# A sparse-attention search on one Trainium2 core: the exp-side score matmul moved ahead of the threshold matmul, the dropped keys' diagonal added last

### What does this kernel compute?

```python
scores = jnp.einsum('bhqd,bhkd->bhqk', Q, K) / np.sqrt(d)      # d = 8, 16 heads, batch 8, s = 512
k_keep = int(s * (1.0 - SPARSITY))                             # 51
vals, idx = jax.lax.top_k(scores, k_keep)
...
sparse = jnp.zeros((n, s), scores.dtype).at[rows, idx.reshape(n, k_keep)].set(vals.reshape(n, k_keep)).reshape(b, H, s, s)
attn = jax.nn.softmax(sparse, axis=-1)
out = jnp.einsum('bhqk,bhkd->bhqd', attn, V)
```

### Which lines change?

In each slot the exp-side matmul of tile k-1, with its wait for the exponential that frees its buffer, is issued ahead of the threshold matmul of tile k, and opens the accumulation in `h_p`. The diagonal matmul stays where it was, behind the threshold matmul (and in slot 13 behind the extra score matmuls), and now closes the accumulation. Nothing else is changed; the number of matmuls is the same.

```diff
+                        back, k = late(s)
+                        if keys(g, back):
+                            q = (r - back) % 2
+                            ch, i = k // QUAD, k % QUAD
+                            at = slice(ch * P, (ch + 1) * P)
+                            wait(pe, s_exp, TILES * (g - back) + k - 1)
+                            pe.matmul(h_p[:, k % 2, :], stack_k[rows_of(i, STAT), q, SIDE_EXP, i // 2, at],
+                                      stack_q[rows_of(i, STAT), q, i // 2, :], start=True, stop=False)
                         back, k = unit(s)
                         if keys(g, back):
                             q = (r - back) % 2
...
                             q = (r - back) % 2
                             ch, i = k // QUAD, k % QUAD
                             at = slice(ch * P, (ch + 1) * P)
-                            wait(pe, s_exp, TILES * (g - back) + k - 1)
                             wait(pe, s_mk, TILES * (g - back) + k + 1)
-                            pe.matmul(h_p[:, k % 2, :], neg_i[:, :], drop[:, ch % 2, i, :], start=True, stop=False)
-                            pe.matmul(h_p[:, k % 2, :], stack_k[rows_of(i, STAT), q, SIDE_EXP, i // 2, at],
-                                      stack_q[rows_of(i, STAT), q, i // 2, :], start=False, stop=True).then_inc(s_hp, 1)
+                            pe.matmul(h_p[:, k % 2, :], neg_i[:, :], drop[:, ch % 2, i, :], start=False, stop=True).then_inc(s_hp, 1)
```

### Where does the old version spend its time?

How to read it: one execution, slowest core, us unless ns; L and a number is a source line. 1 busy time by engine, 2 the same in 40 slices (tenths; PEclk the granted TensorE clock), 3 DMA queues, 4 the chain that set the end, 5 groups by cost and what they waited for, 6 DMA issues and landing times. The chain is left out here.

```text
span 3359.8 us, 65843 instructions
## 1 busy us (share of the span) xinstructions
PE 2679.4 (80%) x16015; PEld 1057.0 (31%) x16015; DVE 2283.5 (68%) x4828; ACT 2144.0 (64%) x4878; POOL 1172.7 (35%) x2719
## 2 busy tenths in 40 slices
PE   6989888998636768878878878787787875888888
PEld 4555556775401111111111111111111241222234
DVE  3666653334646878778787787787877547888745
ACT  3555533333388868888878888887885244777710
POOL 0000000000057656676766766676766000000000
PEclk8999999999855655566555655665655777999988
DMA  3000000001711000100100100100000033111000
GB/s 92 2 2 2 2 2 1 1 0 52 254 24 28 23 23 20 29 27 21 28 21 25 29 22 25 28 23 26 21 25 21 4 131 93 40 40 39 26 1 25
DMA packets 130630, 109.33 MB, mean 33 GB/s; under 512 B 14793, under 2 KB 129641, under 8 KB 130225
## 3 DMA queue, kind: packets, MB, share of 16 engines
q1 hardware_dynamic: 130224, 105.30, 10.6%
HBM read 61.60 MB, written 42.47 MB: 31 GB/s over the span
## 5 line engine op out<-in xcount | busy, mean ns | idle before, releaser
L1403 ACT ACTIVATE se_junk<-se_score,se_nt 128x512 bf16<-128x512 f32 x1024 | 725.0, 711 | 79.8 <-POOL se_nt L1164 62.2
L1148 POOL TENSOR_TENSOR se_work<-se_side,se_score 128x512 f32<-128x512 bf16 x512 | 587.8, 1164 | 186.9 <-DVE se_ext L1461 175.4
L1416 ACT ACTIVATE se_w<-se_h_p 128x512 f32<-128x512 f32 x512 | 300.0, 586 | 261.8 <-PE se_h_p L1360 247.9
L1541 DVE TENSOR_SCALAR se_drop<-se_g_p 128x512 bf16<-128x512 f32 x512 | 351.6, 687 | 154.8 <-PE se_g_p L1344 137.0
L1454 DVE TENSOR_SCALAR_CACHE_REDUCE se_score<-se_cb 128x512 f32<-128x512 f32 x512 | 346.9, 680 | 142.2 <-PE se_cb L1322 121.8
L1344 PE MATMUL se_g_p<-se_stack_q,se_stack_k 54*128 54x512 bf16 x512 | 286.9, 560 | 174.1 <-DVE se_drop L1541 167.3
L1407 ACT ACTIVATE se_side<-se_score,se_level 128x512 bf16<-128x512 f32 x512 | 362.3, 712 | 3.5 <-POOL se_level L1170 2.9
L1864 DVE TENSOR_REDUCE dn_stat<-dn_s_p 128x2 f32<-128x1024 f32 x256 | 306.3, 1220 | 58.6 <-PE dn_s_p L1803 54.6
L1461 DVE MAX8 se_ext<-se_work 128x8 f32<-128x512 f32 x512 | 344.5, 684 | 0.0
L1845 ACT ACTIVATE dn_e<-dn_h_p 128x512 f32<-128x512 f32 x512 | 277.0, 595 | 81.4 <-PE dn_h_p L1788 79.4
L1322 PE MATMUL se_cb<-se_score_k,se_score_q 48*128 48x512 bf16 x512 | 272.0, 570 | 45.8 <-DVE se_score L1454 35.4
(11 more groups left out here) (347 smaller groups left out, 4645.1 us busy)
## 6 DMA issues: line engine op xcount, KB each, us to landing
se_stack_k<-parts SPq DMA_DIRECT2D x128, 96.0 KB, 2.8
parts<-ps_part SPq DMA_DIRECT2D x24, 384.0 KB, 3.1
parts<-ps_part SPq DMA_DIRECT2D x24, 256.0 KB, 2.3
se_score_q<-parts SPq DMA_DIRECT2D x64, 96.0 KB, 2.4
se_score_k<-parts SPq DMA_DIRECT2D x64, 96.0 KB, 2.5
se_stack_q<-parts SPq DMA_DIRECT2D x64, 96.0 KB, 2.5
parts<-pd_part SPq DMA_DIRECT2D x16, 384.0 KB, 3.2
dn_stack_q<-parts SPq DMA_DIRECT2D x64, 96.0 KB, 2.3
```

The source lines that it names most:

```text
L1148: pool.tensor_tensor(work[:, j % 8, :], side[:, j, :], score[:, (r - back) % 2, j, :], ALU.mult).then_inc(s_wk, 1)
L1403: act.activation(junk[:, n % 2, :], score[:, p, col, :], ACT.Sign, bias=nt[:, p, col:col + 1], accum_out=cs[:, p, rnd, col:col + 1]).then_ ...
L1416: act.activation(w[:, ch % 2, i, :], h_p[:, k % 2, :], ACT.Exp).then_inc(s_exp, 1)
L1541: dve.tensor_scalar(drop[:, ch % 2, i, :], g_p[:, :], 0.0, None, ALU.is_lt).then_inc(s_mk, 1)
```

### How long did it take before?

| | |
|---|---|
| Time, median of 3 (lowest, highest) | 3343.64 us (3342.51, 3351.78) |
| The profiled execution's own time, its span | 3361.59 us, 3359.8 us |
| PE busy | 2679.4 us (80%), 16015 matmuls |
| DVE busy | 2283.5 us (68%) |
| ACT busy | 2144.0 us (64%) |
| POOL busy | 1172.7 us (35%) |
| Granted TensorE clock, mean of the span | 0.745 |

### What did the forecast say?

No engine was taken as saturated in the search stage; they wait for one another, with ScalarE's wait for TensorE bounding the gain. 32 groups at 2.8 us save 90 us, giving 3254 us, 80% range 3195 to 3325.

### What happened to the run time?

New time over old: 0.9838, so faster.

| | before | after |
|---|---|---|
| Time, median (lowest, highest) | 3346.55 us (3342.51, 3351.78; 4 runs) | 3294.47 us (3289.29, 3302.46; 4 runs) |
| Ratio, 95% interval | | 0.9838 [0.9822, 0.9854] |
| The profiled execution's own time, its span | 3361.59 us, 3359.8 us | 3296.25 us, 3294.5 us |
| PE busy in the profiled execution | 2679.4 us | 2495.6 us |

The kernel became 52.1 us faster, 1.6%. (The profiled execution of before lay above its median, so the two spans differ by 65.3 us; times are taken from the medians, rows from the profiled executions.)

The account below looks back on a forecast made before the run.

Parts of the forecast that it names:

- That neighbours in opposite halves overlap: Search stage: exp-side matmul directly ahead of the opposite-half threshold matmul should overlap it; same-half pair starts 0.40 us apart.
- That the early issue may fill the wait for the mask: Alternative to overlap: the exp-side matmul fills TensorE's wait for the mask; either way about 0.5 us a slot.
- The saving on TensorE, 7 us a group: About 0.5 us a slot, 8 us a group, less some 1 us for lost partners: 7 us of PE time.
- 1 us for score matmuls that lose their partner: Taken off TensorE's 8 us a group: three score matmuls would lose the matmul they overlap with.
- The sum, 2.8 us a group: Net gain counted for each of 32 head groups in the search stage, 90 us in all.
- ScalarE's wait, 7.7 us a group: Upper bound on the gain: ScalarE's wait for the exponential's scores, 246.7 us over 32 groups.
- ScalarE's own work, 42 us of 50: ScalarE needs about 42 us of each 50 us group itself, so at most its wait for PE can go.
- TensorE's wait for the statistics at the group's turn: Part of ScalarE's wait comes from here, where PE waits for the statistics, 89.9 us in all.
- The fear of a lower clock: A less dense TensorE loses full-clock stretches (granted mean 0.58); 0.7 us a group would give 3366 us; slower 0.06.
- The fear that the wait for ScalarE's exponential delays masks: That wait, now ahead of the threshold matmul, delays masks by its length; other half of the slower case, 0.06.

### Why was the prediction right in its cause and too high in its sum?

**The main cause.** The exp-side and the threshold matmul of neighbouring key tiles read 54 rows each in opposite halves of TensorE's rows (from partition 0 and from 64). Issued one directly behind the other, they run at the same time. With the two `h_p` matmuls merely changed in place, so that the pair is adjacent but nothing is issued ahead of the wait for the mask, the kernel took 3299.64 us against 3366.58 us, ratio 0.981 [0.978, 0.984]; the change itself gave 0.984 [0.982, 0.985]. With the changed order kept and the exp-side matmul moved to the same row half as its neighbour, the gain was gone: 0.998 [0.997, 1.000]. The change took 52.1 us off, 3346.55 to 3294.47 us. From 1060 to 2580 us it has 328 pairs of neighbouring matmuls that start within 0.12 us of each other, the kernel before had 102.

**That neighbours in opposite halves overlap: right.** In the changed kernel's timeline such a pair starts at 1484.85 and 1484.85 us; with both in one half such a pair starts 0.40 us apart at the low clock. The Trainium skill, "TensorE: Matmul & The Clock Gate", Part 3 (Packing small matmuls), says that matmuls placed in different row groups run concurrently in the array, with starts some 4 ns apart; by that rule, the trace agrees for this pair, at its resolution of 0.01 us; behind a wait the second start often came 0.10 us later.

**That the early issue may fill the wait for the mask: wrong as a source of gain.** The forecast gave both ways, "overlap, or the first fills the wait", the same value. The overlap alone gave all of the gain. When the matmul is early but shares the half, the time is 0.2% below that of before, and VectorE's wait for threshold scores is 184.2 us against 137.0: the threshold matmul, and the mask, come later. Two kernels with the exp-side matmul on all 128 rows, where nothing can pair with it, point the same way, the early order 0.9% slower than the old one (0.9962 against 0.9877); but there the early order also changes between matmuls of 128 and of fewer rows four times a slot instead of twice, which costs time too.

**The saving on TensorE, 7 us a group (0.5 us in nearly every slot): near in number, partly by luck.** TensorE's busy time fell from 2679.4 to 2495.6 us, 183.8 us or 5.7 us for each of 32 groups. But from 1060 to 2580 us only 189 of 491 exp-side matmuls start within 0.12 us of a threshold matmul. The forecast took off 1 us for score matmuls that lose their partner; they did not: 136 pair with an exp-side matmul, against 84 before. In all there are about 7 pairs a group more than before, out of 16 slots. At 0.40 us each, the distance of two matmuls in one half at the low clock, they come to about 3 us a group at most; this is an estimate. By elimination, the rest of the 5.7 us is left to the higher clock, which the forecast did not count on.

**The sum, 2.8 us a group: too high.** 52.1 / 32 = 1.6 us. The step that was mis-sized is how much of TensorE's time reaches the end; the 2.8 us were set below a bound (ScalarE's wait, 7.7 us a group) and not worked out. ScalarE's own work, 42 us of 50 in the forecast, is 41 by its busy time, 1307 of 1600 us. ScalarE's wait for the exponential's scores did fall by 70.5 us (246.7 to 176.2), or 2.2 us a group. This wait alone doesn't tell the gain: with the matmul early but in the same half it fell too, to between 171.8 and 211.5 us (for 39.7 us of it the releaser isn't recorded), and the kernel gained 0.2%. And in the changed kernel ScalarE's wait for GpSimd's `nt` rose by 15.7 us, TensorE's two waits on GpSimd rose from 36.3 to 108.6 us, and its wait for VectorE's masks from 162.3 to 204.6 us. TensorE's wait for the statistics at the group's turn (where one group of heads gives way to the next), from which part of the gain was to come, stayed (89.9 to 95.8 us). That this is a cap, and not an overlap half used, three runs show. With the two matmuls changed in place there were 403 such pairs instead of 328, and the ratio was 0.981 [0.978, 0.984]; with the exp-side matmul left out altogether it was 0.983 [0.980, 0.985]; and with three quarters of the diagonal matmul left out too it was 0.981 [0.979, 0.984]. The change had thus taken nearly all that TensorE could give. What sets the cap stays open: the waits point at GpSimd's chain and at VectorE's masks, and no run shortened the work of either.

**The fear of a lower clock: wrong in sign.** TensorE's granted clock over the stage rose from 0.58 to 0.64, a mean of its two levels, 1.2 and 2.4 GHz. How much of the 52.1 us is clock stays open. It isn't needed where TensorE's work is taken away: without the exp-side matmul the kernel gained as much at a granted clock of 0.59, as before the change. But it could have carried a part: the order of before with the exp-side matmul on 128 rows had a clock of 0.68 and a ratio of 0.988, with no overlap of that matmul at all. No run has the overlap at the old clock.

**The fear that the wait for ScalarE's exponential delays masks: too small to matter.** VectorE's wait for the threshold scores went from 137.0 to 143.5 us, 0.2 us a group.

### What carries over to other kernels?

Matmuls that read only one half of TensorE's rows (48 and 54 here) are worth ordering by the half: put two of opposite halves directly behind one another, and a matmul over all rows in front of or behind the pair, not between. Expect little from moving work ahead of a wait in an in-order queue for its own sake: here it gained 0.2%, and what stood behind that wait came later. And before giving an engine more relief, leave the work out once: here that run set the limit near 1.8%, and the change was already there.

### What did the runs show of the hardware that was not expected?

**Reading more rows raised the granted clock.** The same exp-side matmul on 128 rows instead of 54, in the order of before and with no matmul added, had a granted clock of 0.68 from 1060 to 2560 us against 0.59, and the kernel was 1.2% faster, although its product was no use. Whether the number of rows or the second head's values in them raise it isn't separated. With the exp-side matmul left out the clock was 0.59, with most of the diagonal one gone too 0.54.

**A change between a matmul over 128 rows and one over 54 costs time.** At the low clock the exp-side matmul starts 0.54 us behind the diagonal one when it reads 54 rows, and 0.40 us when it reads 128; the score matmul behind it, on 48 rows, then moves from 0.40 to 0.56 or 0.57 us. From the run with the order of before and the exp-side matmul on 128 rows:

```profile
1519.10 0.61 PE L1361 MATMUL se_h_p<-se_drop,se_neg_i 128*128 128x512 bf16 x1
1519.50 0.63 PE L1362 MATMUL se_h_p<-se_stack_q,se_stack_k 128*128 128x512 bf16 x1
1520.06 1.03 PE L1324 MATMUL se_cb<-se_score_k,se_score_q 48*128 48x512 bf16 x2
```

The Trainium skill, "TensorEngine Tiling (Array Packing)", Key Properties, states that changing the tiling mode, not just the tile, drains TensorE. Taking 128 rows and 54 rows as two such modes, these rows agree: 0.14 to 0.17 us at each change, at the low clock.
